# Scores of the next batch ahead of the last aggregation read, an earlier x load, fewer fills at the start, and the last norm by halves

### What does this kernel compute?

```python
feats   = jnp.einsum('bnf,hfo->bhno', h, kernel)
f_self  = jnp.einsum('bnf,hfd->hbnd', h, attention_kernel)
f_other = jnp.einsum('bnf,hfd->hbdn', h, attention_kernel_2)
masked  = a * jnp.einsum('hbnd,hbdm->hbnm', f_self, f_other)
masked  = where(masked >= 0, masked, 0.2 * masked) / sqrt(16) + where(a == 0, -1e9, 0)
attn    = softmax(masked, -1) * (a != 0)
gat     = relu(einsum('bhnm,bhmo->bhno', attn, feats) + bias)
x = layernorm(x + gat)                                  # heads side by side: 4 x 16 = 64
x = layernorm(x + (adj / clip(adj.sum(2), 1)) @ x)      # eps 1e-5
```

### Which lines change?

`attend_lists` is cut into `attend_scores`, which runs on VectorE for `next_b` ahead of `aggregate(b, (5,))`, and `attend_tops`, which runs after it and the keys; TensorE's `share_tops` moves to the end of the period, and ScalarE's exponentials move ahead of two casts. `messages` moves out of `prod` into the work tile `sq`. The load of x for `after_next` is issued before the adjacency loads and before the store of y. The fills of the two gathered tiles are gone, the fills and small products of the start are reordered, and the padded weights are loaded later with a semaphore of their own. In the last batch the second layer norm is done by halves of the tiles on VectorE, with only the square roots on ScalarE.

```diff
-        messages = prod[:, SN * F:SN * F + T * F].rearrange("p (t f) -> p t f", t=T)
+        messages = sq
...
# sync (DMA queue): period
                 load_residual(b)
                 if after_next:
+                    load_x(after_next)
                     load_adj(after_next, range(4))
                 if b.j:
                     store_y(batches[b.j - 1])
                 if after_next:
-                    load_x(after_next)
                     write_table(after_next)
...
# sync, start: loads of w_self_pad and w_other_pad
+                             w.rearrange("h f o -> f h o")).then_inc(pads_in, 16)
...
-            sp.wait_ge(cleared, 4)
+            sp.wait_ge(cleared, 2)
...
# gpsimd, start
             pool.memset(sq, 0.0).then_inc(cleared, 1)
-            pool.memset(gathered[0][:, :, :], 0.0).then_inc(cleared, 1)
-            pool.memset(gathered[1][:, :, :], 0.0).then_inc(cleared, 1)
             pool.memset(quarter_adj[:, :], 0.0).then_inc(cleared, 1)
...
# tensor, start
-            pe.wait_ge(weights_in, 16 * 5)
+            pe.wait_ge(weights_in, 16 * 3)
             pe.wait_ge(bias_in, 16)
             pe.wait_ge(const_ready, 16)
             pe.wait_ge(psum_cleared, 1)
-            pe.wait_ge(spread_ready, 1)
-            pe.matmul(misc[:, 0:P], spread..., spread...).then_inc(same_row_ps_ready, 1)
-            pe.wait_ge(same_row_ready, 1)
-            pe.wait_ge(key_mat_ready, 1)
...
# tensor, period
-                    extract(next_b, range(EARLY, T), lambda: share_tops(b))
-                else:
-                    share_tops(b)
+                    extract(next_b, range(EARLY, T))
...
                     for g in range(KG):
                         aggregate(b, g)
+                if next_b:
+                    share_tops(next_b)
...
             project(batch0)
+            pe.wait_ge(spread_ready, 1)
+            pe.matmul(misc[:, 0:P], spread..., spread...).then_inc(same_row_ps_ready, 1)
+            pe.wait_ge(key_mat_ready, 1)
+            pe.wait_ge(pads_in, 32)
             extract(batch0, range(T))
+            pe.wait_ge(same_row_ready, 1)
             rank_rows(batch0)
             forward_rows(batch0)
             project(batch1)
             extract(batch1, range(EARLY))
+            share_tops(batch0)
...
# scalar, period
-                    copy_adjT(next_b, range(EARLY, EARLY + 3))
+                    copy_adjT(next_b, (EARLY,))
                 exponentials(b)
                 if next_b:
-                    copy_adjT(next_b, range(EARLY + 3, T))
+                    copy_adjT(next_b, range(EARLY + 1, T))
...
                 for g in range(KG):
                     if after_next:
                         copy_adjT(after_next, (g,))
+                    if not next_b and g == 5:
+                        last_root(0)
...
-            last_deviation(batches[-1])
-            last_normalise(batches[-1])
+            last_root(1)
...
# vector
-            dve.memset(ring_flat[:, :, :], 0.0)
-            dve.memset(mid[:, :, :], 0.0)
-            dve.memset(misc[:, :], 0.0).then_inc(psum_cleared, 1)
             dve.memset(w_all[F:F + 1, :], 0.0).then_inc(pad_ready, 1)
             dve.memset(xT[F:F + 1, :], 1.0)
+            dve.memset(mid[:, :, :], 0.0)
+            dve.memset(ring_flat[:, :, :], 0.0)
+            dve.memset(misc[:, :], 0.0).then_inc(psum_cleared, 1)
...
-            def attend_lists(b):
+            def attend_scores(b):
...
+                return s
+
+            def attend_tops(b, s):
                 dve.wait_ge(tops_ps_ready, b.j + 1)
...
+            def half_moments(b, s, n):
+                t0, t1 = HALVES[n]
+                v, wide = centred[:, t0:t1], [P, t1 - t0, F]
+                dve.wait_ge(message_ready, T * b.j + t1)
+                dve.wait_ge(y_stored, Y0 + 48 * b.j)
+                s.after(s(dve.tensor_tensor(v, x1[:, t0:t1, :], messages[:, t0:t1], ALU.subtract)))
+                s.after(s(dve.tensor_reduce(last_stat[:, 0, t0:t1], v, X, ALU.add)))
+                s.after(s(dve.tensor_scalar(last_stat[:, 0, t0:t1], last_stat[:, 0, t0:t1], 1.0 / F, None, ALU.mult)))
+                s.after(s(dve.tensor_tensor(v, v, last_stat[:, 0, t0:t1].unsqueeze(2).broadcast_to(wide), ALU.subtract)))
+                s.after(s(dve.tensor_tensor(u[:, t0:t1], v, v, ALU.mult)))
+                dve.tensor_reduce(last_stat[:, 1, t0:t1], u[:, t0:t1], X, ALU.add).then_inc(half_var_ready, 1)
+
+            def half_scale(s, n):
+                t0, t1 = HALVES[n]
+                v, wide = centred[:, t0:t1], [P, t1 - t0, F]
+                dve.wait_ge(half_std_ready, n + 1)
+                s.after(s(dve.reciprocal(last_stat[:, 3, t0:t1], last_stat[:, 2, t0:t1])))
+                return dve.tensor_tensor(v, v, last_stat[:, 3, t0:t1].unsqueeze(2).broadcast_to(wide), ALU.mult)
...
# vector, period
-                attend = attend_lists(b)
+                attend = attends[b.j]
...
+                if not next_b:
+                    halves = Steps(dve, half_step, 0)
+                    aggregate(b, (3,))
+                    half_moments(b, halves, 0)
+                    aggregate(b, (4, 5))
+                    half_scale(halves, 0)
+                    half_moments(b, halves, 1)
+                    half_scale(halves, 1).then_inc(y_ready, 1)
+                    return
                 aggregate(b, range(3, 5))
                 if after_next:
                     take_keys(after_next, (1,))
+                if next_b:
+                    attends.append(attend_scores(next_b))
                 aggregate(b, (5,))
                 if after_next:
                     take_keys(after_next, (2,))
+                if next_b:
+                    attend_tops(next_b, attends[next_b.j])
                 finish(b, agg)
...
             take_keys(batch1, (0, 1, 2))
+            attends = [attend_scores(batch0)]
+            attend_tops(batch0, attends[0])
             pipeline(period)
-            last_scale(batches[-1])
```

More of the change, by code:

```diff
@@ L251, in gat_resnorm_kernel @@
         d_list_ps = misc[:, 384:386]
+        pads_in = sem("pads_in")
         weights_in, bias_in, const_ready, pad_ready, mask_ready, cleared, psum_cleared = (
@@ L291, in gat_resnorm_kernel @@
         var_ready, std_ready = sem("var_ready"), sem("std_ready")
+        half_step, half_var_ready, half_std_ready = sem("half_step"), sem("half_var_ready"), sem("half_std_ready")
         mean_ready, last_squared, last_std_ready, last_step, scale_ready = (
@@ L408, in _ @@
             sp.dma_start(w_all[F:F + 1, FEAT:SELF], bias.rearrange("a b h o -> (a b) (h o)")).then_inc(bias_in, 16)
-            for dst, w in ((w_self_pad, w_self), (w_other_pad, w_other)):
-                sp.dma_start(dst[:, :].rearrange("f (h o) -> f h o", h=HEADS)[:, :, 0:ATT],
-                             w.rearrange("h f o -> f h o")).then_inc(weights_in, 16)
             def load_x(b):
@@ L460, in _ @@
             load_x(batch1)
+            for dst, w in ((w_self_pad, w_self), (w_other_pad, w_other)):
+                sp.dma_start(dst[:, :].rearrange("f (h o) -> f h o", h=HEADS)[:, :, 0:ATT],
+                             w.rearrange("h f o -> f h o")).then_inc(pads_in, 16)
             sp.wait_ge(bias_in, 16)
@@ L579, in _ @@
             pool.wait_ge(dram_init, 48)
-            pool.wait_ge(cleared, 4)
+            pool.wait_ge(cleared, 2)
             gather_rows(batch0)
@@ L594, in _ @@
             pe.wait_ge(psum_cleared, 1)
-            pe.wait_ge(spread_ready, 1)
-            pe.matmul(misc[:, 0:P], spread[:, :, :].rearrange("k q r -> k (q r)"),
-                      spread[:, :, :].rearrange("k q r -> k (q r)"), start=True, stop=True
-                      ).then_inc(same_row_ps_ready, 1)
-            pe.wait_ge(same_row_ready, 1)
-            pe.wait_ge(key_mat_ready, 1)
             def project(b):
@@ L652, in keys_of_tile, with extract @@
                     last.then_inc(keys_ps_ready, 1)
-            def extract(b, tiles, between=None):
+            def extract(b, tiles):
                 for t in tiles:
-                    if between and t == tiles[0] + 3:
-                        between()
                     transpose_tile(b, t)
@@ L853, in period @@
                         aggregate(b, g)
+                if next_b:
+                    share_tops(next_b)
             batch0, batch1 = batches[:2]
             project(batch0)
+            pe.wait_ge(spread_ready, 1)
+            pe.matmul(misc[:, 0:P], spread[:, :, :].rearrange("k q r -> k (q r)"),
+                      spread[:, :, :].rearrange("k q r -> k (q r)"), start=True, stop=True
+                      ).then_inc(same_row_ps_ready, 1)
+            pe.wait_ge(key_mat_ready, 1)
+            pe.wait_ge(pads_in, 32)
             extract(batch0, range(T))
+            pe.wait_ge(same_row_ready, 1)
             rank_rows(batch0)
@@ L918, in last_deviation, with last_root @@
                                ).then_inc(last_std_ready, 1)
```

(14 more changed lines are left out.)

### What does the profiler show before the change?

One profiled execution on the slowest core, in us unless ns is written; L12 is line 12 of the kernel. 1 busy time (PEld: TensorE's weight loads), 2 busy tenths in 40 slices (PEclk: granted clock), 3 DMA queues, 4 the chain that ended last, 5 costly groups with the idle time before them and its releaser, 6 DMA issues.

```text
span 638.7 us, 13650 instructions
## 1 busy us (share of the span) xinstructions
PE 426.4 (67%) x5170; PEld 401.8 (63%) x5170; DVE 423.4 (66%) x1131; ACT 312.8 (49%) x631; POOL 395.9 (62%) x367
## 2 busy tenths in 40 slices
PE   0685663678964897679767996499658975371190
PEld 0674653668954797569756896489547975271190
DVE  8322631995599468966697569936995589867721
ACT  0264252314585366744673568436753577134315
POOL 8037677767775767857775767577767777570000
PEclk9998786766987598668976798659975997695686
DMA  5399289566968497848965796759693983221101
GB/s 158 112 318 328 85 253 235 135 217 153 263 179 267 101 237 225 264 87 232 274 208 145 187 283 169 223 132 241 201 285 93 222 247 68 68 47 28 27 2 25
DMA packets 75654, 112.16 MB, mean 176 GB/s; under 512 B 45796, under 2 KB 57798, under 8 KB 75558
## 3 DMA queue, kind: packets, MB, share of 16 engines
q1 hardware_dynamic: 64550, 87.85, 42.2%
q0 software_dynamic: 11008, 23.05, 20.1%
HBM read 101.26 MB, written 9.61 MB: 174 GB/s over the span
## 4 chain that ended last, share of the span: by engine, by line
PE 38%; DVE 31%; DMA 8%; issue 7%; ACT 6%; SPq 5%; POOL 3%; POOLq 1%; ACTq 0%; DVEq 0%
PE mid L819 15%; PE mid L617 8%; PE ring L629 5%; PE mid L648 5%; SPq L396 4%; ACT work L923 4%; DVE prod L1215 4%; POOL gathered L525 3%; DMA x_in<-in_x_dram 3%; PE mid L606 3%; DMA adj_in<-in_adj_dram 3%; DVE keys L1080 3%; DMA gathered<-table,quarter_index 3%; DVE prod L1205 2%; DVE score L1211 2%
## 5 line engine op out<-in xcount | busy, mean ns | idle before, releaser
L525 POOL DMA_INDIRECT gathered<-table,index x192 | 222.8, 1160 | 96.1 <-DVE index L1069 49.1
L888 ACT CAST adjT<-ring 128x1536 fp8e4<-128x1536 bf16 x96 | 133.9, 1406 | 87.9 <-PE ring L629 53.5
L819 PE MATMUL mid<-x_parts,adjT 128*128 128x192 bf16 (+3 forms) x1152 | 117.5, 264 | 24.4 <-DVE x_parts L1382 24.4
L819 PEld LDWEIGHTS mid<-x_parts,adjT 128*128 128x128 fp8e4 (+3 forms) x1152 | 108.8, 106 | 26.8 <-DVE x_parts L1382 24.6
L525 POOL DMA_INDIRECT gathered<-table,list_index x96 | 103.2, 1075 | 29.2 <-issue 28.6
L629 PE MATMUL ring<-ident_bf,adj_in 128*128 128x128 bf16 (+3 forms) x1152 | 88.6, 235 | 31.8 <-DMA adj_in<-in_adj_dram 22.4
L629 PEld LDWEIGHTS ring<-ident_bf,adj_in 128*128 128x128 bf16 (+3 forms) x1152 | 79.4, 110 | 38.8 <-DMA adj_in<-in_adj_dram 25.6
L648 PE MATMUL mid<-key_mat,adjT 128*128 128x128 f16 (+1 forms) x1248 | 92.5, 230 | 12.4 <-ACT adjT L888 11.7
L648 PEld LDWEIGHTS mid<-key_mat,adjT 128*128 128x128 fp8e4 (+1 forms) x1248 | 80.9, 104 | 15.8 <-issue 9.2
L1080 DVE MAX8 keys<-mid 128x8 f32<-128x252 f32 x96 | 36.0, 416 | 53.3 <-PE mid L648 53.3
L1390 DVE TENSOR_REDUCE prod<-mid 128x128 f32<-128x384 f32 x48 | 26.7, 556 | 62.9 <-PE mid L819 62.9
(11 more groups left out here) (202 smaller groups left out, 716.0 us busy)
## 6 DMA issues: line engine op xcount, KB each, us to landing
adj_in<-in_adj_dram SPq DMA_DIRECT2D x88, 750.0 KB
table<-proj SPq DMA_DIRECT2D x8, 704.0 KB
adj_in<-in_adj_dram SPq DMA_DIRECT2D x8, 468.8 KB
gathered<-table,index POOLq DMA_INDIRECT x192
x_in<-in_x_dram SPq DMA_DIRECT2D x8, 352.0 KB
gathered<-in_x_dram SPq DMA_DIRECT2D x8, 352.0 KB
out_dram<-work SPq DMA_DIRECT2D x8, 352.0 KB
gathered<-table,list_index POOLq DMA_INDIRECT x96
```

The source lines that it names most:

```text
L525: pool.indirect_dma_start(dst, None, src, bass.IndirectOffsetOnAxis(ap=index, axis=0), bounds_check=last, oob_is_err=False).then_inc(semap ...
L819: last = pe.matmul(mid[0:ROWS[t], g % 2, 256 * (t % 2):256 * (t % 2) + 3 * F], adjT[b.p][0:ROWS[c], c, P * t:P * t + ROWS[t]], x1_upper[0: ...
L888: act.copy(adjT[b.p][:, :, P * t:P * t + ROWS[t]], ring[:, t % 2, :, 0:ROWS[t]], saturate=False).then_inc(adjT_ready, 1)
```

### What were the times without the change?

| | |
|---|---|
| time, median of 3 runs | 640.67 us (638.64 to 641.21) |
| profiled execution: time, span of its trace | 640.45 us, 638.7 us |
| busy share of the span: TensorE, VectorE, ScalarE, GpSimd | 67%, 66%, 49%, 62% |
| chain that ended last: TensorE, VectorE, DMA, ScalarE, GpSimd | 38%, 31%, 8%, 6%, 3% |
| GpSimd's gathers of the row slots (line 525) | 192 of 1160 ns mean |
| ScalarE's cast of an adjacency tile (line 888) | 96 of 1406 ns mean |

### Did it help?

New time over old: 0.9904, so faster.

The changed kernel takes 632.98 us (median of 20 runs, 629.86 to 637.95) against 640.78 us before (20 runs): ratio 0.9904, 95% interval 0.9877 to 0.993. It is 7.8 us faster (1%), where 28 us were forecast. The profiled execution of the changed kernel has a span of 629.7 us.

What follows compares the result with a forecast made beforehand. Two loops were taken to share the bound: TensorE during a batch's second matmuls, VectorE's chain elsewhere, with TensorE waiting for x. Gains of 15 + 3 + 6 + 6 - 2 = 28 us gave 613 us, range 598 to 626.

Steps and rivals of the forecast that it cites:

- the moved scores: VectorE, ahead of the last addition: fill about 2 us idle, delay it nearly 3; keys 0.5 us sooner per period, 3 us.
- The rival that was named: Delayed additions hold ScalarE's copies and TensorE 4 us more in seven periods, x wait unrecovered: about 650 us; chance 0.02 slower.
- Early x load: TensorE's wait for x, 18.5 us in six periods: load issued before the store recovers 2.5 of each 3 us, 15 us.
- Start: Without fills and waiting for key constants, the first projection begins 5 to 9 us earlier; adjacency loads follow: 6 us gained.
- End: Last norm in half-sized VectorE passes, 11 us becoming about 5: 6 gained; older norm no longer fills a gather wait: 2 lost.

### Why was the prediction wrong?

The direction was right; 28 us were forecast and 7.8 us came. The main cause is the moved scores of the next batch, which the sum counted as 3 us gained: with them alone back at their old place and everything else changed, the kernel took 597.26 us, 35.7 us less than the changed kernel's 632.98.

**The step that failed, of the moved scores, "Put ahead of the last addition (377.63) they fill about 2 us of idle time, but delay that addition by nearly 3 us".** It let the list products (VectorE's first multiplications on the gathered list rows) begin as soon as VectorE was free, about 376 us in the trace before, and had no wait for the gathers in it. The products need the gathers of the next batch, and VectorE had come to them so late before (11.6 to 13.7 us after the start of GpSimd's last gather) that it didn't wait in the middle batches. The views of the trace before don't show when the data landed; its semaphore records, as far as they are kept, have it about 6 to 10 us after that start, up to about 3 us after VectorE was free for them. So a wait was there to be found, but a smaller one than came: VectorE was free 5.5 to 7.6 us after that start before the change, and 2.3 to 3.6 us after it in the changed kernel, where TensorE no longer waits for x. There the data land 7.0 to 9.9 us after the start, VectorE waits 4.7 to 7.7 us in each middle period, and the last addition comes at 373.54 although TensorE had finished its products near 363: about 10 us late, where nearly 3 were forecast.

**What the wait costs is what stands behind it.** The period is a loop: list rows (the mark, VectorE's row of the list's first quarter), gathers, list products, softmax and sums, next list rows. Medians of six middle periods, and the mean of seven for the period, in us:

| kernel | list rows to list products | products to next list rows | period |
|---|---|---|---|
| before | 38.7 | 29.3 | 67.5 |
| changed | 32.9 | 36.0 | 69.0 |
| changed, scores back | 35.0 | 29.5 | 64.5 |
| changed, scores and x load back | 38.7 | 29.3 | 67.6 |
| changed, only VectorE's order moved | 33.6 | 38.6 | 71.3 |
| changed, addition first, TensorE's and ScalarE's order moved | 33.1 | 36.0 | 69.0 |

The moved scores let the products start 2.1 us earlier after the list rows (35.0 to 32.9), no more, since the gathers have to land; and they lengthen the other half by 6.5 us. With the old order ScalarE's casts of the adjacency tiles 6 and 7 run before and during the wait, and VectorE takes their keys (the neighbour indices) 4.7 to 4.9 us after the start of the products; with the new order all that begins after the wait, and the keys come 11.4 us after it. Either path suffices: with the shared tops and the exponentials back, VectorE's late addition still held ScalarE's casts (648.77 us); with the addition ahead of the wait, TensorE's shared tops (a small product that joins the highest scores of the longest lists) still held the transposes (634.33 us). The order costs something without a wait too: with the x load put back alone, two middle periods had no wait for gathers and still took 70.0 and 69.6 us, against 67.6 us with the scores back as well.

**The rival that was named** (the delayed additions hold ScalarE and TensorE, with about 650 us) had the mechanism, and its 4 us a period was near the 4.5 us measured (64.5 to 69.0). It was given little chance (0.02 slower, 0.03 the same), and the prediction doesn't say what would delay the addition by more than the scores themselves take; the landing of the gathers does. It didn't come out slower than before only because start and end bring 19.4 us.

**Early x load, 15 us forecast** (2.5 of about 3 us of waiting for x in each of six periods). The wait is gone as said, but its worth depends on the scores: 23.5 us with the scores at the old place (620.79 to 597.26), 5.3 us with them moved (638.26 to 632.98), where most of it turns into waiting for the gathers. So the sum added terms that are not independent. The 23.5 us also exceed the 18.5 us of the wait: the term counted the wait alone, and TensorE's clock differs behind it. With scores and x load back, transposes and projection of the period looked at follow a wait of 3.19 us and take 10.4 us at a granted clock of 0.50 (1.2 GHz); with only the scores back they take 5.6 us at 1.00 (2.4 GHz), and the projections of all batches 37.0 instead of 59.8 us. How the 23.5 us divide between wait and clock was not tested.

**Start, 6 us forecast; 13.9 us measured** (fewer fills, and a projection that doesn't wait for the key constants). The term was mis-sized: the projection begins 14.0 us earlier (21.60 to 7.59), not 5 to 9, and nothing of that is lost behind it. x had landed when TensorE asked, the first adjacency tiles were there when the projection ended, and TensorE waited for the later ones about as long as before (6.7 and 7.5 us), so the whole shift reached the first list rows (74.99 to 61.09). How it divides between fills and order is not shown: the 32-row copy falls from 5.73 to 0.21 us without the fills, but in the changed kernel it starts at 11.52, when the projection already runs, so the new order alone may have been enough for the projection.

**End, 6 less 2 us forecast; 5.5 us measured** from the last list rows on, and 6.2 us with the scores and the x load back (90.9 to 84.7), so this was about right. The 4.44 us that the prediction calls VectorE's wait for gathers in the last batch run from the start of the last gather to its landing; VectorE itself stood idle there for 2.55 us.

With the terms as measured, 13.9 + 5.5 + 23.5 - 35.7 = 7.2 us, against 7.8 us in the times. The 23.5 and the 35.7 us share a run, so this tests only the start and the end. With the x load back the moved scores cost 17.5 us (620.79 to 638.26), half as much.

**Why the gathers land late.** Around one such wait of the changed kernel (354 to 369 us) the DMA engines are busy for 0.92 of the time. With nine tenths of the adjacency traffic of batches 2 to 7 left out, the last gather takes 5.0 to 5.4 instead of 7.0 to 9.9 us; in the last batch of the changed kernel, which no adjacency load accompanies, 4.27 us. The Trainium skill, "DMA: Bandwidth & Descriptors", section on queues, rings and completion order, says that each DMA engine takes turns between the queues that have work for it, a packet at a time; the trace agrees in that the gathers, on a queue of their own, get slower with the traffic of the other. The 4.44 us from the last gather to the products that the trace before showed in the last batch came without that traffic, and so told too little about the middle ones. Yet the late landing is not the whole cost: with the thin loads the kernel took 611.75 us (one run), 21 us under the changed kernel but still more than with the scores back and all loads, and the half after the products stayed at 36.0 us.

### What carries over to other kernels?

An instruction that the profile shows without a wait may be without one only because its engine comes late to it; before moving it ahead, find when its data land, from the issue and from a stretch with the same traffic. If it can wait at its new place, list all that stands behind it, on its own engine and, through semaphores, on the others: each engine took its work in order in these traces, and two paths through the same wait have to be freed together. A loop across batches pays for every microsecond added to it once a batch, while what is taken off the start or the end counts once. And terms of one sum can be tied: a load that comes earlier lets an engine reach another wait earlier, and the gain is spent there.

### What did the runs show of the hardware?

A VectorE copy of 32 rows took 5.73 us while GpSimd filled the two gathered tiles (4.47 us each), and a cast beside it 5.66 us; without those fills they took 0.21 us each. VectorE's own fills of 128 x 1200 values took 1.06 us in both traces, so they were not held up. The Trainium skill, "SBUF — State Buffer", section on the two separate sides, says that VectorE and GpSimd share a pair of ports that one instruction holds to its end; the trace agrees for the copies in that they were held, but to the end of the third of three fills in a row (17.22), not only of the one that ran when they began (12.46). GpSimd's fills in the trace before:

```profile
7.99 4.47 POOL L519 MEMSET gathered<- 128x5248 f32 x1
12.40 4.47 POOL L520 MEMSET gathered<- 128x5248 f32 x1
16.81 0.41 POOL L521 MEMSET quarter_adj<- 128x375 f32 x1
```

and the two copies of VectorE in the same trace:

```profile
11.57 5.73 DVE L1045 COPY spread<-ident 32x128 f32<-32x128 f32 x1
11.71 5.66 DVE L1047 CAST ident_bf<-ident 128x128 bf16<-128x128 f32 x1
```

TensorE's granted clock differed with what stood before the same work. In the run with scores and x load back, transposes and projection ran at 0.50 (1.2 GHz) after 3.19 us of waiting for x, and the projection took 7.95 us; with the early load and no such wait they ran at 1.00 (2.4 GHz), and it took 4.14 us. The wait is not the only thing that counts: in the changed kernel three of the seven later transposes of x take 2.71 instead of 1.47 us (granted clock 0.50) without any wait for x, and the projections behind them take 4.4 to 4.7 us.
